# Cross attention on Trainium2: quarter-array masks, paired score products, and one exponential for two PSUM banks

## The chip, the cores and the metric

One core of one Trainium2 chip. Its engines run side by side and are tied by semaphores: TensorE (PE, matrix products into PSUM; PEld its weight loads), VectorE (DVE), ScalarE (ACT), GpSimd (POOL) and SyncE (SP, which issues most of the DMAs). The metric is the device time of one execution in microseconds (us), lower is better.

## The reference, cut to what matters

The kernel is a gated block: one cross attention of 256 queries over 1601 keys for each of 16 batch rows, and six layers of local attention with a feed-forward part. The change touches the cross attention only:

```python
qh = split_heads(layernorm(x) @ w_q + b_q)      # 16 heads of 8, 256 queries
kh = split_heads(ctx @ w_k + b_k)               # 1601 keys
vh = split_heads(ctx @ w_v + b_v)
scores = einsum('bhqd,bhkd->bhqk', qh, kh) / sqrt(8)
scores = where(mask, -1e9, scores)              # mask: per batch row, query and key
out = einsum('bhqk,bhkd->bhqd', softmax(scores), vh)
x = x + tanh(g) * (out @ w_o + b_o)
```

## The kernel before

`build` runs `cross_phase` (all 16 rows), then `ffn_phase` (the six layers). In `cross_phase` every engine has its own program, written out by hand in one function `iteration(cur, nxt, prev, base)` each; an iteration computes the scores of row `cur`, prepares the operands of row `nxt` and finishes row `prev`. The 16 heads go in four groups `q` of four heads; a group has KT = 13 key tiles `kt` (12 of 128 keys, one of 65). So a row has 52 steps (q, kt), and the order of the work inside a step is the order of the code.

Float32 accuracy on bfloat16 products: K and Q are split into three bfloat16 parts, which are laid in 72 partitions of `k_op` (one buffer for each group) and `q_op`, so that one product over 72 rows sums the wanted part products; three more rows add the negated maximum of the query.

One step on PE (lines of the kernel before):
- the max units (L736, tile `b_s`, two buffers of two banks): the group after next is scored ahead, to find each query's maximum. 16 units a group stand in 13 steps, one or two to a step. An even unit has keys 0 to 1023 (512 and 512 columns), an odd one 1024 to 1600 (512 and 65). VectorE adds the mask and takes the maximum (L509);
- the masks and scores of this step (L750, L754, tiles `b_e0`, `b_e1`): for each half `i` (two heads) the transposed mask is brought in by a product with the identity, 512 columns, and the two heads' scores of 256 columns are added. Each half has a bank, and waits only for the exponential of its own bank in the step before;
- the value products of the step before (L656, `b_pv`): four heads in four 32-column parts of the array;
- where the table `uses` says so, one more product into the bank `b_p`: in group 0 sums, K projection ("k"), output projection and means; in group 1 Q projection ("q") and V projection ("v", L688); in every group at kt = 7 the transposes of the maxima ("max").

ACT takes the exponential of each half (L436, 512 columns, `eT`), and between them the copies that split K and Q (L445, L451, L455), and at kt = 9 of each group three DMA issues that bring the negated maxima into `q_op` (L480), after POOL has split them. SP has one list of DMAs (L264 `k_op`, L319 `q_op`, and others), each behind its waits. When VectorE has copied a group's value sums (L631), the group is done.

## Time and profile before

| | us |
|---|---|
| three runs, median (lowest to highest) | 5792.77 (5790.32 to 5793.39) |
| the profiled execution, own time | 5784.99 |
| its span in the trace | 5783.2 |
| busy in the span: PE, ACT, DVE, POOL | 5490.1, 3995.5, 3631.9, 2653.2 |

The cross attention fills the first 1980 us or so, the layers the rest. A row of a timeline gives the start, the length (of a merged run of the same instruction, with the tail of the last product), the engine, the line, the tiles and the count. A matmul's record is longer than the time it holds PE; what it holds is read from one start to the next. A float32 product is two passes, so two records.

### The profile page before, as it was taken

Reading aid. Unit: us, or ns where it says so; the run is one execution under the profiler, and the core shown is the slowest. Engines: PE = TensorE matmul, PEld = TensorE weight load, DVE = VectorE, ACT = ScalarE, POOL = GpSimd, SP = SyncE. Lnnn points to the kernel's source line nnn. Section 1 sums busy time; section 2 is a strip of 40 time slices with the busy share of each in tenths; the row PEclk is TensorE's granted clock in tenths of the full one; section 3 lists DMA queues with packets and bytes.
Section 4 is the critical chain, followed back from the end, with each engine's and each line's share of the span. In section 5 each row is a group of like instructions: output and inputs, shape, how many; then the busy total and the mean of one; then the engine's idle time right before and its main releaser. Section 6 shows DMA issues by size and latency. Waiting matters only on the chain.

```text
span 5783.2 us, 146589 instructions
## 1 busy us (share of the span) xinstructions
PE 5490.1 (95%) x51848; PEld 3278.6 (57%) x51848; DVE 3631.9 (63%) x8009; ACT 3995.5 (69%) x10790; POOL 2653.2 (46%) x2284
## 2 busy tenths in 40 slices
PE   5999999999999789999999999999999999999997
PEld 2444444444444356666666666666666666666665
DVE  3666776677667456666666666666666666656664
ACT  2555555555555478787887778787888788878885
POOL 2211221112211166656665666666666666665663
PEclk9999999999999899999999999999999999999999
DMA  3232222222332133333333333333333333333332
GB/s 85 61 71 74 57 73 67 74 64 66 74 75 63 54 103 97 100 104 108 97 100 99 108 100 101 94 109 103 102 93 108 104 104 93 97 115 103 93 98 89
DMA packets 144825, 517.35 MB, mean 89 GB/s; under 512 B 29884, under 2 KB 46140, under 8 KB 125676
## 3 DMA queue, kind: packets, MB, share of 16 engines
q1 hardware_dynamic: 142572, 507.58, 31.0%
q8 instruction: 427, 7.00, 0.5%
q14 instruction: 290, 2.38, 0.1%
q10 hardware_dynamic: 1536, 0.40, 0.0%
HBM read 224.98 MB, written 30.68 MB: 44 GB/s over the span
## 4 chain that ended last, share of the span: by engine, by line
PE 44%; ACT 12%; issue 6%; DVE 2%; POOL 1%; DMA 0%; SPq 0%; ACTq 0%; DVEq 0%; POOLq 0%
PE b_qk L1442 9%; PE b_c L1483 6%; PE b_pt L1381 5%; PE b_o L1401 5%; ACT probs L1144 5%; PE b_sc L1369 4%; PE b_nv L1417 3%; PE b_qk L1453 3%; PE b_sc L1360 2%; ACT L1183 2%; ACT L79 2%; PE b_c L1513 2%; PE b_nv L1513 1%; ACT ln_n L1109 1%; PE b_c L1488 1%
## 5 line engine op out<-in xcount | busy, mean ns | idle before, releaser
L436 ACT ACTIVATE eT<-b_e 128x512 f32<-128x512 f32 (+1 forms) x1664 | 903.2, 594 | 871.5 <-PE b_e L754 751.2
L1144 ACT ACTIVATE probs<-b_sc,nb,rq 128x96 f32<-128x96 f32 (+1 forms) x3072 | 1322.5, 449 | 8.7 <-DVE nb L1277 7.5
L509 DVE CUSTOM_DVE_ANT_0 junk<-b_s,mq 128x1024 bf16<-128x1024 f32 (+1 forms) x1024 | 998.9, 990 | 373.3 <-PE b_s L736 359.1
L1068 POOL TENSOR_TENSOR probs<-probs,rsums 128x512 f32<-128x512 f32 (+1 forms) x768 | 717.2, 934 | 666.4 <-DVE rsums L1213 665.9
L1268 DVE TENSOR_REDUCE b_sc<-b_sc 128x4 f32<-128x512 f32 (+1 forms) x768 | 486.1, 633 | 837.6 <-PE b_sc L1369 837.5
L1131 ACT ACTIVATE probsT<-b_pt 128x512 f32<-128x512 f32 x768 | 455.9, 594 | 579.7 <-PE b_pt L1381 579.7
L1442 PE MATMUL b_qk<-xs,weights 128*128 128x256 f32 x3072 | 740.3, 384 | 59.5 <-ACT sq L1158 31.8
L750 PE MATMUL b_e<-mk,identb 128*128 128x512 bf16 (+1 forms) x1664 | 636.7, 383 | 20.6 <-ACT eT L436 19.9
L1144 ACT ACTIVATION_READ_ACCUMULATOR probs<-b_sc,nb,rq 128x1 f32 x3072 | 645.9, 210 | 0.0
L754 PE MATMUL b_e<-q_op,k_op 75*128 75x256 bf16 (+1 forms) x3328 | 639.8, 273 | 0.0
L1442 PEld LDWEIGHTS b_qk<-xs,weights 128*128 128x128 f32 x3072 | 556.4, 191 | 144.9 <-issue 74.5
L1401 PEld LDWEIGHTS b_o<-probsT,v 128*64 128x64 f32 x9216 | 373.0, 137 | 453.3 <-issue 453.3
L1247 DVE TENSOR_TENSOR rot_s<-b_qk,rot_tab 128x512 f32<-128x512 f32 x768 | 525.3, 684 | 127.2 <-PE b_qk L1442 114.7
L1037 POOL TENSOR_TENSOR kT<-kT,rot_p 128x1024 f32<-128x1024 f32 x192 | 454.6, 2368 | 306.1 <-DMA rot_p<-rot_s 302.5
L1401 PE MATMUL b_o<-probsT,v 128*64 128x64 f32 (+1 forms) x9216 | 515.7, 247 | 34.2 <-DVE oT L1205 26.9
L736 PE MATMUL b_s<-k_op,q_op 72*128 72x512 bf16 (+1 forms) x2048 | 504.0, 343 | 27.2 <-DVE smax L509 13.7
L1158 ACT ACTIVATE sq<-b_qk 128x512 f32<-128x512 f32 x768 | 439.1, 599 | 125.1 <-DVE kT L1253 65.5
L656 PE MATMUL b_pv<-eT,vx 128*9 128x256 f32 x6656 | 518.1, 383 | 2.8 <-ACT eT L436 2.8
L1381 PE MATMUL b_pt<-ident,probs 128*128 128x128 f32 x3072 | 504.0, 287 | 1.1 <-POOL probs L1068 1.1
L1045 POOL TENSOR_TENSOR kT<-kT,rkb 128x1024 f32<-128x1024 f32 x192 | 452.1, 2355 | 110.8 <-DMA rkb<-rk_scr 110.8
L1037 POOL TENSOR_TENSOR qT<-qT,rot_p 128x1024 f32<-128x1024 f32 x192 | 453.0, 2359 | 89.5 <-DMA rot_p<-rot_s 70.4
L754 PEld LDWEIGHTS b_e<-q_op,k_op 75*128 75x128 bf16 (+1 forms) x3328 | 332.4, 100 | 252.5 <-issue 5.2
(133 smaller groups left out, 8348.8 us busy)
## 6 DMA issues: line engine op xcount, KB each, us to landing
rot_p<-rot_s SPq DMA_DIRECT2D x768, 256.0 KB, 2.4
rkb<-rk_scr SPq DMA_DIRECT2D x192, 512.0 KB, 6.4
k_op<-k_scr SPq DMA_DIRECT2D x192, 300.2 KB
v<-v SPq DMA_DIRECT2D x192, 256.0 KB, 3.6
k_scr<-kp SPq DMA_DIRECT2D x48, 400.2 KB, 3.5
weights<-in_ffn_w SPq DMA_DIRECT2D x27, 512.0 KB, 5.0
ctxT<-in_ctx SPq DMA_DIRECT2D x17, 800.5 KB, 8.7
q_op<-q_scr SPq DMA_DIRECT2D x144, 64.0 KB
```

What stands on the lines that cost most here:

```text
L436: nc.scalar.activation(eT[0:n, g % 2, i * 512:(i + 1) * 512], b_e[i][0:n, :], ACT.Exp).then_inc(s["e_ready"], 1)
L509: nc.vector.tensor_tensor_reduce(junk[:, half, 0:n], b_s[u % 2][:, 0:n], mq[:, p, qt, half * 1024:half * 1024 + n], 1.0, LOWEST, ALU.add, ...
L656: last = nc.tensor.matmul(b_pv[32 * h:32 * h + DK + 1, 0:S], vx[0:n, p, kt, 4 * q + h, :], eT[0:n, g % 2, h * S:(h + 1) * S], start=(kt == ...
L750: nc.tensor.matmul(b_e[i][0:n, :], identb[0:n, 0:n], mk[0:n, p, kt, :].unsqueeze(1).to_broadcast([n, 2, S]), start=True, stop=False, skip_ ...
L754: last = nc.tensor.matmul(b_e[i][0:n, j * S:(j + 1) * S], k_op[q][0:MROW + 3, 2 * i + j, kt * P:kt * P + n], q_op[0:MROW + 3, p, 4 * q + 2 ...
L1037: nc.gpsimd.tensor_tensor(dst, dst, rot_p[:, i % 2, :].rearrange("p (j t) -> p j t", j=4), ALU.add).then_inc(s["sum_ready"], 1)
L1068: nc.gpsimd.tensor_tensor(pu, pu, rsums[:, u % 2, :].unsqueeze(2).to_broadcast([P, 4, w]), ALU.mult).then_inc(s["pn_ready"], 1)
L1144: last = nc.scalar.activation(probs[:, t, k % 2, 2 * e + h, c0:P], b_sc[:, 512 * e + h * w:512 * e + (h + 1) * w], ACT.Exp, bias=nb[:, k % ...
L1247: nc.vector.tensor_tensor(per_block(rot_s[:, q % 2, 512 * (i % 2):512 * (i % 2 + 1)]), per_block(src), rot_tab[:, tab + 1, :].unsqueeze(1) ...
L1381: last = nc.tensor.transpose(b_pt[:, i * P:(i + 1) * P], probs[:, t, u % 2, i, :], ident[:, :])
L1401: last = nc.tensor.matmul(b_o[r, o0 + q0:o0 + q1], v[:, p, tile, vc], probsT[:, u % 2, c + q0:c + q1], start=True, stop=True, skip_group_c ...
L1442: last = nc.tensor.matmul(b_qk[:, 512 * (i % 2) + x * S:512 * (i % 2) + (x + 1) * S], weights[:, c0:c0 + P], xs[:, p, :], start=True, stop ...
```

## The change

- Max units: a unit is now two products of 401 columns, over 64 rows each: one on partitions 0 to 63, one on 64 to 127 of the operands `k_s`, `q_s`, which hold 64 of the 72 part rows, twice, with different keys. Unit parity chooses the keys 0 to 400 and 800 to 1200, or 400 to 800 and 1200 to 1600.
- Masks: where a tile has 128 keys, four products of 64 rows by 64 columns of the array, 512 columns each. For the second half the keys of a tile are taken 64 later (64 keys are appended, the first ones again), so that the two halves use different quarters; the V projection follows with two products of half the columns for each key tile.
- One exponential of 1024 columns over both banks of `b_e` in place of two of 512. It counts two on its semaphore, and the masks of the next step wait for both.
- `k_op` has two buffers for four groups; `k_s` has two. The list of DMAs on SP is written anew: ten loads of `k_s` a group, 16 of `q_s` a row.
- The rows of ones are filled by VectorE instead of DMAs.

```diff
-        k_op = [sb(f"k_op{i}", [P, 4, KEYS], BF16) for i in range(4)]
+        k_op = [sb(f"k_op{i}", [P, 4, KEXT], BF16) for i in range(2)]
+        k_s = [sb(f"k_s{i}", [P, 4, S_KEYS], BF16) for i in range(2)]
+        q_s = sb("q_s", [P, 2, HX, S], BF16)
...
-        b_e = [ctx.enter_context(nc.psum_tensor(f"b_e{i}", [P, 512], F32)) for i in range(2)]
+        b_e = ctx.enter_context(nc.psum_tensor("b_e", [P, 2, 512], F32))
...
+            def load_ks(b, p, q):
+                src = k_scr[p].rearrange("c (d h) k -> (c d) h k", d=DK)[:, 4 * q:4 * q + 4, :]
+                for tile in range(2):
+                    keys = slice(S_HALF * tile, S_HALF * tile + S_KEYS)
+                    for a in range(3):
+                        r = DH * tile + 16 * a
+                        sp.dma_start(k_s[q % 2][r:r + 16, :, :], src[0:16, :, keys]).then_inc(ks_in[q % 2], 16)
+                    for a in range(2):
+                        r = DH * tile + 48 + 8 * a
+                        sp.dma_start(k_s[q % 2][r:r + DK, :, :], src[16:24, :, keys]).then_inc(ks_in[q % 2], 16)
...
                 if cur:
+                    sp.wait_ge(s["s_done"], count("s_done", cur[0], 48))
+                    sp.wait_ge(s["e_done"], count("e_done", cur[0], 4 * KT))
                 if nxt:
                     b, p = nxt
+                    load_ks(b, p, 0)
+                    sp.wait_ge(s["qscr_in"], count("qscr_in", b, 48))
+                    load_qs(p)
+                if cur:
+                    load_k(*cur, 3)
...
-                            for i in range(2):
-                                act.wait_ge(s["e_done"], count("e_done", b, 2 * g + i + 1))
-
-                                act.wait_ge(s["pv_done"], count("pv_done", b, g - 1))
-                                nc.scalar.activation(eT[0:n, g % 2, i * 512:(i + 1) * 512], b_e[i][0:n, :],
-                                                     ACT.Exp).then_inc(s["e_ready"], 1)
+                            act.wait_ge(s["e_done"], count("e_done", b, 2 * g + 2))
+
+                            act.wait_ge(s["pv_done"], count("pv_done", b, g - 1))
+                            nc.scalar.activation(eT[0:n, g % 2, :], b_e[0:n, :, :].rearrange("p i n -> p (i n)"),
+                                                 ACT.Exp).then_inc(s["e_ready"], 2)
...
-                            last = nc.tensor.matmul(b_p[0:n, t * P:(t + 1) * P], ctxT[:, k0:k0 + n],
-                                                    w_sb[:, XW_V:XW_V + P], start=True, stop=True)
+                            wv = w_sb[:, XW_V:XW_V + P].rearrange("p (g i e) -> p g i e", g=4, i=2)
+                            to = b_p[0:n, t * P:(t + 1) * P].rearrange("p (g i e) -> p g i e", g=4, i=2)
+                            for i2 in range(2):
+                                last = nc.tensor.matmul(to[:, :, i2, :], ctxT[:, k0 + TURNED * i2:k0 + TURNED * i2 + n],
+                                                        wv[:, :, i2, :], start=True, stop=True)
...
                                 for c in range(2):
-                                    k0 = half * 1024 + c * 512
-                                    n = min(512, KEYS - k0)
-                                    last = nc.tensor.matmul(b_s[u % 2][:, c * 512:c * 512 + n],
-                                                            q_op[0:MROW, p, 4 * sq + h, qt * P:(qt + 1) * P],
-                                                            k_op[sq][0:MROW, h, k0:k0 + n], start=True, stop=True)
+                                    r = slice(c * DH, (c + 1) * DH)
+                                    last = nc.tensor.matmul(b_s[u % 2][:, 512 * c:512 * c + CHUNK],
+                                                            q_s[r, p, 4 * sq + h, qt * P:(qt + 1) * P],
+                                                            k_s[sq % 2][r, h, 400 * half:400 * half + CHUNK],
+                                                            start=True, stop=True)
...
+                            if n == P:
+
+                                pe.wait_ge(s["e_ready"], count("e_ready", b, 2 * g))
+                                for i in range(2):
+                                    for to in range(2):
+                                        frm = (to + i) % 2
+                                        r, ro = slice(frm * DH, (frm + 1) * DH), slice(to * DH, (to + 1) * DH)
+                                        nc.tensor.matmul(b_e[ro, i, :], identb[r, r],
+                                                         mk[r, p, kt + (i and to), :].unsqueeze(1).to_broadcast([DH, 2, S]),
+                                                         start=True, stop=False, skip_group_check=True)
```

PE in group 1, step kt = 3: its max unit (`b_s`), masks and scores (`b_e`), the value products (`b_pv`) and the bank of the value projection behind them (`b_p`). Before:

```order
L736 MATMUL b_s1<-k_op2,q_op 128x512
L736 MATMUL b_s1<-k_op2,q_op 128x65
L750 MATMUL b_e0<-mk,identb 128x512
L754 MATMUL b_e0<-q_op,k_op1 128x256 x2
L750 MATMUL b_e1<-mk,identb 128x512
L754 MATMUL b_e1<-q_op,k_op1 128x256 x2
L656 MATMUL b_pv<-eT,vx 9x256 x4
L688 MATMUL b_p<-w_sb,ctxT 128x128 x4
```

Now:

```order
L769 MATMUL b_s1<-k_s0,q_s 128x401 x2
L790 MATMUL b_e<-mk,identb 64x512 x4
L802 MATMUL b_e<-q_op,k_op1 128x256 x4
L687 MATMUL b_pv<-eT,vx 9x256 x4
L722 MATMUL b_p<-w_sb,ctxT 128x4x16 x8
```

The second half's mask has moved ahead of the first half's scores: the masks of both halves stand together behind one wait for ACT (`e_ready`), all four score products behind them, and the projection has twice the products at half the width.

SP, from the parts of Q written out (`q_scr`) to the next masks (`m8`), a row in the middle. Before:

```order
L310 DMA q_scr<-qp 128x256 [waits qlo_ready,start_in]
L310 DMA q_scr<-qp 128x256 x2
L319 DMA q_op<-q_scr 8x4096 [waits start_in,e_done,qscr_in]
L319 DMA q_op<-q_scr 8x4096 x8
L264 DMA k_op1<-k_scr 24x6404 x3
L264 DMA k_op2<-k_scr 24x6404 [waits e_done,start_in]
L264 DMA k_op2<-k_scr 24x6404 x2
L255 DMA ctxT<-in_ctx 128x1601 [waits vx_ready,start_in]
L258 DMA m8<-in_mask_q 128x3202 [waits mk_ready,mq_ready,start_in]
```

Now, the first rows of the same stretch:

```order
L343 DMA q_scr<-qp 128x256 [waits qlo_ready]
L343 DMA q_scr<-qp 128x256 x2
L280 DMA k_s0<-k_scr 16x4x801 [waits e_done,s_done,kscr_in]
L280 DMA k_s0<-k_scr 16x4x801 x2
L283 DMA k_s0<-k_scr 8x4x801 x2
L280 DMA k_s0<-k_scr 16x4x801 x3
L283 DMA k_s0<-k_scr 8x4x801 x2
L286 DMA q_s<-q_scr 8x4096 [waits qscr_in]
L286 DMA q_s<-q_scr 8x4096 x15
L272 DMA k_op1<-k_scr 24x6660 x3
L263 DMA ctxT<-in_ctx 128x1665 [waits vx_ready]
L280 DMA k_s1<-k_scr 16x4x801 [waits e_done,s_done]
```

Between the parts of Q and the next load of `k_op` stand now 26 loads of the max units' operands, and they wait for the scores of group 1 (`e_done`); `q_op` itself has moved behind the start of group 3.

## Rows read from the trace of the kernel before

**Rows 1.** Page, part 1: busy us (share of the span) xinstructions.

```profile
PE 5490.1 (95%) x51848; PEld 3278.6 (57%) x51848; DVE 3631.9 (63%) x8009; ACT 3995.5 (69%) x10790; POOL 2653.2 (46%) x2284
```

**Rows 2.** Groups by form, 200 to 1800: busy us, mean ns | idle before, releasers.

```profile
L436 ACT ACTIVATE eT<-b_e 128x512 f32<-128x512 f32 x1301 | 706.1, 595 | 647.9 <-PE b_e L754 543.1 <-issue 53.6 <-PE b_pv L656 49.3
L509 DVE CUSTOM_DVE_ANT_0 junk<-b_s,mq 128x1024 bf16<-128x1024 f32 x434 | 530.7, 1223 | 210.3 <-PE b_s L736 200.1 <-DVE smax L588 7.2 <-issue 2.8
...
L509 DVE CUSTOM_DVE_ANT_0 junk<-b_s,mq 128x577 bf16<-128x577 f32 x433 | 327.9, 757 | 78.8 <-PE b_s L736 76.6 <-DVE smax L509 0.2
...
L445 ACT ACTIVATE kf<-b_p,vec 128x512 f32<-128x512 f32 x42 | 28.9, 687 | 40.3 <-PE b_p L681 40.3
...
L445 ACT ACTIVATE kf<-b_p,vec 128x65 f32<-128x65 f32 x14 | 4.4, 316 | 3.8 <-PE b_p L681 3.8
```

**Rows 3.** Timeline of PE, group 2: start us, us, line, xcount.

```profile
884.02 0.41 PE L736 MATMUL b_s<-k_op,q_op 72*128 72x512 bf16 x2
884.27 0.38 PE L750 MATMUL b_e<-mk,identb 128*128 128x512 bf16 x1
884.49 0.38 PE L754 MATMUL b_e<-q_op,k_op 75*128 75x256 bf16 x2
...
884.93 0.38 PE L754 MATMUL b_e<-q_op,k_op 75*128 75x256 bf16 x2
885.24 0.62 PE L656 MATMUL b_pv<-eT,vx 128*9 128x256 f32 x8
885.79 0.61 PE L736 MATMUL b_s<-k_op,q_op 72*128 72x512 bf16 x2
886.24 0.38 PE L750 MATMUL b_e<-mk,identb 128*128 128x512 bf16 x1
```

**Rows 4.** Timeline of ACT, same stretch.

```profile
884.91 1.08 ACT L436 ACTIVATE eT<-b_e 128x512 f32<-128x512 f32 x2 [1.14 <-PE b_e L754]
```

**Rows 5.** Timeline of VectorE: copies of value sums, ends of groups 0 to 2.

```profile
844.38 0.42 DVE L631 COPY u<-b_pv 128x256 f32<-128x256 f32 x1 [0.51 <-PE b_pv L656]
...
873.99 0.42 DVE L631 COPY u<-b_pv 128x256 f32<-128x256 f32 x1 [0.51 <-PE b_pv L656]
...
899.82 0.42 DVE L631 COPY u<-b_pv 128x256 f32<-128x256 f32 x1 [0.51 <-PE b_pv L656]
```

**Rows 6.** Timeline of PE, second phase: quarter products.

```profile
3002.28 0.30 PE L1360 MATMUL b_sc<-lmask,identb 64*64 64x256 bf16 x4
3002.38 0.63 PE L1369 MATMUL b_sc<-kT,qT 64*64 64x128 f32 x16
```

**Rows 7.** Timeline of ACT, group 0, another row.

```profile
709.54 1.54 ACT L451 ACTIVATE kp<-kf 128x1601 bf16<-128x1601 f32 x1
...
717.73 1.80 ACTq L480 DMA_DIRECT2D q_op<-mp  x3
719.63 1.08 ACT L436 ACTIVATE eT<-b_e 128x512 f32<-128x512 f32 x2 [3.82 <-issue]
```

**Rows 8.** Timeline of PE there: mask released by ACT.

```profile
720.77 0.39 PE L750 MATMUL b_e<-mk,identb 128*128 128x512 bf16 x1
```

**Rows 9.** Timeline of PE, second phase: one-column products.

```profile
2107.86 1.40 PE L1504 MATMUL b_nv<-par,weights 128*128 128x1 f32 x12
```

**Rows 10.** Timeline of PE, group 1: a bank of the value projection.

```profile
855.72 1.16 PE L688 MATMUL b_p<-w_sb,ctxT 128*128 128x128 f32 x8
```

**Rows 11.** Timeline of SP: issues of the q_op loads.

```profile
871.67 3.03 SPq L319 DMA_DIRECT2D q_op<-q_scr  x9
```

**Rows 12.** Windows: us, busy by engine, PEclk, DMA share, GB/s.

```profile
871.60:887.10 15.50, 15.50 (x132) 6.56 (x131) 10.15 (x23) 8.48 (x17) 0.00 (x0) 1.00 0.60 99
924.50:930.50 6.00, 6.00 (x44) 2.60 (x36) 3.81 (x9) 2.43 (x5) 0.00 (x0) 1.00 0.80 177
```

**Rows 13.** Windows of the first row, same columns.

```profile
122.70:126.20 3.50, 0.08 (x3) 0.02 (x2) 1.91 (x4) 0.67 (x2) 0.71 (x2) 1.00 0.01 2
127.40:141.00 13.60, 13.60 (x61) 5.03 (x54) 4.52 (x10) 5.91 (x11) 5.89 (x2) 0.50 0.47 145
```

More of the change, by code:

```diff
@@ L52 @@
 KT = -(-KEYS // P)
+TURNED = DH
+KEXT = KEYS + TURNED
+CHUNK = 401
+S_HALF = 800
+S_KEYS = S_HALF + 1
+MASKED = 4 * CHUNK
 TURN = 7
@@ new lines, in load_q_parts, with load_qs @@
+            def load_q_parts(dst, r, p, a, done):
+                sp.dma_start(dst[r:r + DK, p, :, :], q_scr[p, a].rearrange("(d h) q -> d h q", d=DK)
+                             ).then_inc(s[done], 16)
+            def load_qs(p):
+                for tile in range(2):
+                    for a in range(3):
+                        for c in range(2):
+                            load_q_parts(q_s, DH * tile + 16 * a + DK * c, p, a, "qs_in")
+                    for a in range(2):
+                        load_q_parts(q_s, DH * tile + 48 + DK * a, p, a, "qs_in")
@@ L268, in _, with load_q @@
+            def load_q(p):
+                for a in range(3):
+                    for c in range(3):
+                        load_q_parts(q_op, 24 * a + DK * c, p, a, "qop_in")
             load_ctx(0)
             load_masks(0)
-            sp.wait_ge(set_pool, N_SETX)
-            for i in range(4):
-                sp.dma_start(k_op[i][MROW:MROW + 3, :, :], onesr[:, :].unsqueeze(1).to_broadcast([3, 4, KEYS])
-                             ).then_inc(ones_in, 16)
+            sp.wait_ge(set_dve, N_SETD)
```

141 lines of the change are left out of this document (75 added, 66 removed).

## The prediction

> All times are microseconds (us). A **step** is one key tile of one head group: 13 steps to a group, 4 groups to a batch row, 16 rows, 832 steps. F is the start of a step's mask products on TensorE (PE).
>
> **What bounds the kernel now.** I read the page's busy shares first: PE 95%, no other engine over 69% [rows 1]. Then the groups by form, for the length of each operation [rows 2], and last PE's own timeline in the middle of a row [rows 3], where the reader is to see a gapless order: max products 884.02, mask 884.27, score pair 884.49, second mask, second pair 884.93, value products 885.24, max products 885.79, next mask 886.24. That step took 1.97, and each piece starts when the one before has streamed. A 512-column mask takes 0.22, a pair of 256-column products 0.22, so the two halves take 0.88. From the last pair to the value products 0.31 pass, 0.22 of it streaming: 0.09 is the change from full tiles to 32-column tiles. Value products with the change back take 0.55, a max unit of 1024 keys 0.45, one of 577 keys 0.25 (884.02 to 884.27). ScalarE (ACT) works 1.08 of such a step [rows 4] and waits for PE. So PE's own work sets the time, and an exponential ends well before PE comes back to its bank, since each half has a bank. The four groups of a row take, between copies of the value sums, 29.6 for group 1 and 25.8 for group 2 [rows 5]; group 0, with most side work, is the longest.
>
> **The change, part by part.**
>
> *Two max products at a time* (code L769): a unit was 512+512 or 512+65 columns one after the other, 0.45 or 0.25. Now it is 401 columns on each 64-row half, together: 401 of 512 columns' 0.22 = 0.17. That both halves run together is shown by the second phase, whose 64*64 products do: four masks of 256 columns start at 3002.28, and the next products start 0.10 later, the time of one [rows 6]. Saved: 0.08 to 0.28 a unit. VectorE's reduction: 1024 columns 1223 ns, 577 columns 757 ns [rows 2], so 1.04 ns a column and 0.99 for 802 columns; a pair of units costs the same as before.
>
> *Quarter masks* (L790): two masks of 0.22 become four quarters in 0.21, by [rows 6]. Saved 0.22.
>
> *Tile shapes*: PE changed shape twice a step, now four times (64-row, 64*64, full, 32-column). At 0.09 to 0.12 each, two more cost 0.20. One of the four, quarters to full tiles, lies between mask and scores.
>
> *One exponential of 1024 columns* (ACT, L465): 512 columns take 595 ns; the slope from 65 to 512 columns out of the same memory is (687-316)/447 = 0.83 ns a column [rows 2], so 1024 take 1.02. Two of 512 took 1.08 together. ACT saves 0.06, but the masks of the next step write both banks, so now they wait until the whole exponential has ended, and the exponential waits for all four score products. The two engines alternate where they overlapped. The loop, from F to F: quarter masks 0.21, shape change 0.10, three score products 0.33 with 0.01 for stagger, from the start of the fourth to ACT's start 0.31 (pair at 884.49, so its second at 884.60; ACT at 884.91 [rows 3, 4]), exponential 1.02, and from ACT's end to PE's start 0.06 (ACT 719.63+1.08 = 720.71, mask 720.77 [rows 7, 8]). Sum **2.04**.
>
> PE's own path, F to F, is now: masks and scores 0.76, change 0.10, value products and change 0.55, max unit 0.17, change 0.10: 1.68 with one unit, 1.85 with two. So in every step without side work the loop through ACT is longer than PE's work: all that the first two parts save lies beside an exponential. A plain step was 0.88+0.09+0.55 and its max units: 1.77 with the short one, 1.97 with the long one, 2.22 with both; 1.99 on the mean of group 2 (25.83/13 [rows 5]).
>
> Sums per row:
> - Group 2: 12 steps of 2.04, one of 65 keys (full-tile masks one after the other) at 2.14, and the three ACT DMA issues of the maxima, 1.80 [rows 7]. They begin during step 9's exponential, when POOL has split the maxima, and outlast it; the next exponential is some 0.3 late (an estimate: 0.4 of the 1.02 gone at their begin, against a gap of 1.02 to the next). 26.9 against 25.8: +1.1. Group 3 has the same steps; its last is in the seam below: +0.7.
> - Row seam: the last value products of a row wait for the last exponential, and the first step has no value products to fill ACT's time. From the same pieces: 2.87+2.04 against about 2.5+1.3: +1.0.
> - Group 1: eight plain steps +1.1; the q bank -0.4 (PE-bound); the value projection (L722), each matmul now two of half width with the same weights. Half the columns do not halve it: twelve one-column passes on 128x128 float32 weights took 1.40, 0.11 each [rows 9], as much as a 128-column pass does (1.16 for 8, with the tail of the last [rows 10]). So 16 passes, +0.9 for each of three full banks, less 0.2 saved elsewhere in these PE-bound steps, and +0.1 for the short bank: +2.1. Together +2.8.
> - Group 0: ten steps hold a bank and stay bound by PE: 1.68 or 1.85 plus 0.10 for one more change plus the bank, against 1.78 to 2.22 plus the bank, near -1.0 together. Against it stands the chain in its middle: the first split of K on ACT at 709.54, POOL's subtraction and the maxima after it, DMA issues 717.73, exponential 719.63 [rows 7]: 10.1 that don't shrink (1665 for 1601 keys: +0.2), and the second split of 1.6 behind an exponential that now must end first, +0.6. About +0.1.
>
> 5.7 a row, 16 rows: **+91**. An error of 0.05 in the loop moves this by about 30.
>
> *Loads.* The max products get their own operands, k_s and q_s. For the next row's group 0 both are issued when group 1's scores are done: ten k_s loads (2 x 64 x 4 x 801 x 2 bytes = 0.82 MB) and behind them on SP's queue 16 q_s loads of 64 KB (1.05 MB). The first max unit that needs them stands seven steps into group 2: 7 x 2.04 + 0.1, plus 1.41 from the last mask to that unit, less 1.2 from the last mask of group 1 to its scores' end: 14.6. Before, nine q_op loads and three of k_op, 1.5 MB, went out one behind the other from 871.67 [rows 11], and 99 GB/s moved until 887.1 [rows 12]. At that rate 1.87 MB take 18.9, so PE waits 4.3, of which 0.3 was the step's slack: 4.0 in 15 rows, **+60**. Bounds: three k_op loads alone went at 177 GB/s [rows 12]; all at that rate is 10.6, and no wait. If the mix's k_op loads (0.92 MB) went at 177 too, 5.2 of the 15.4, its q loads (0.59 MB) took 10.2, 58 GB/s; then 4.6 for k_s and 18 for q_s make 22.7, a wait of 8.1 and 7.8 past the slack: +117. I take the mix as a whole, the nearest row: both sorts on one queue. Behind the waiting max unit stand the scores of step 7, so ACT and then the row wait too. The k_op loads for groups 1 to 3, now two buffers for four, have 13 steps (26) each for 0.92 MB and hide behind them; without that cover they'd cost 6 a group. The stores of the row before are moved behind two of these loads on SP; the next to wait for them is VectorE a row later.
>
> *Clock.* PE idle for 3.5 at 122.7 was followed by 13.6 at a granted 0.50 (1.2 GHz), with PE never idle [rows 13]; a steady stretch has 1.00 (2.4 GHz) [rows 12]. A wait of 4 in each row can bring that. At half clock PE's path doubles to 3.4, over the loop: in 13.6 four steps instead of 6.7, 5.4 lost. Bounds 0 and 5.4 a row; the middle, 2.7 in 15 rows, **+41**.
>
> *Start and rest.* Seven more q loads before the first max unit, 0.46 MB at 99 GB/s: +5. The ones' DMAs give way to VectorE fills before the first product, beside loads: nothing. The second phase is untouched.
>
> Sum: 91+60+41+5 = +197 on the profiled execution's own 5785.0; the median of the runs shown is 7.8 above that: **5990**.
>
> **The rivals.**
> 1. *The loads land in time* (25%): for it the 177 GB/s of k_op alone; against it that q_op came in the mix at half that rate. Then no wait and no half clock: 5785+91+5+8 = 5889.
> 2. *PE stays the bound, faster than before* (10%): if the loop through ACT ran under PE's path, plain steps would fall to 1.72 on the mean, 34 a row at -0.27, with the value projection still +2: about -8 a row, 5670; with a load wait of 6.6 (seven shorter steps to hide it) about 5770. It decides at a loop of 1.72, that is an exponential of 0.70 for 1024 columns. The slope of 0.83 ns speaks against it; for it only that the start at 0.31 and the release at 0.06 come from few places.
> 3. *The quarters do not run together* (7%): in [rows 6] each row half of the array writes a bank of its own (L1360), while here each bank gets both row halves (L790). If such pairs took turns, masks take 0.43 and both paths grow by 0.21 in 48 steps a row: +161, 6150.
>    The Trainium skill, "TensorEngine Tiling (Array Packing)", Gotcha 1 under Restrictions and Gotchas, says that different row tiles cannot access the same PSUM bank at once; by that rule rival 3 would hold, and no row here shows such a pair.
> 4. *Break-even* (6%): loop and waits at their low ends, within 0.2%.
>
> That the two max products run one after the other would change little: 0.17 more on a path with 0.36 of slack.
>
> **How the numbers follow.** Forecast 52%, 5930 to 6110: its own bounds are the load wait (0 to 117) and the clock (0 to 81). The range of 8 in 10 takes rival 1 with its loop error: 5860 to 6110; it leaves out rivals 2, 3 and 4. 0.2%, about 12 us, is what a measurement of this kernel can tell from no change. Faster 0.11, same 0.05, slower 0.84.
>
> **What would show it.** After: exponentials of 1024 columns at 1.02, about 2.04 from start to start in groups 2 and 3; PE idle before the masks, released by ACT, some 0.3 in plain steps; four mask products starting within 0.01; 16 passes of 0.11 in a value bank; PE waiting for DMA once a row in the middle of group 2, and a granted clock of 0.50 behind it. Wrong if plain steps take under 1.9 (rival 2), or over 2.2 with masks in two pairs (rival 3), or if PE never waits for k_s or q_s (rival 1).

## The result, and the profile after

The changed kernel takes **6197.0 us** (median of 4 runs, 6191.8 to 6202.1) against 5792.4 beside it: ratio **1.070**, 95% interval 1.068 to 1.072, so 405 us slower. The forecast was 5990 with a range of 5860 to 6110: the sign was right, the time was 87 us beyond the range.

Page, part 1, then part 2's row of the granted clock (slices of 155 us; the first 15 are the cross attention), against [rows 1]:

```profile
PE 5608.5 (91%) x53800; PEld 3203.1 (52%) x53800; DVE 3642.5 (59%) x8011; ACT 3950.5 (64%) x9958; POOL 2659.2 (43%) x2283
...
PEclk9888888998898896999999999999999999999999
```

TensorE (PE) is busy 118 us longer, though the change takes columns off its max products and masks: at the halved clock each operation takes longer, as the lines below show. A plain step of the changed kernel, PE's timeline, against [rows 3]:

```profile
961.43 0.34 PE L769 MATMUL b_s<-k_s,q_s 64*128 64x401 bf16 x2
962.11 0.41 PE L790 MATMUL b_e<-mk,identb 64*64 64x512 bf16 x4 [0.34 <-ACT eT L465]
962.45 0.61 PE L802 MATMUL b_e<-q_op,k_op 75*128 75x256 bf16 x4
963.00 0.62 PE L687 MATMUL b_pv<-eT,vx 128*9 128x256 f32 x8
963.55 0.52 PE L769 MATMUL b_s<-k_s,q_s 64*128 64x401 bf16 x4
964.24 0.41 PE L790 MATMUL b_e<-mk,identb 64*64 64x512 bf16 x4 [0.18 <-ACT eT L465]
```

ScalarE's (ACT's) timeline of the same stretch, against [rows 4]:

```profile
961.03 1.02 ACT L465 ACTIVATE eT<-b_e 128x1024 f32<-128x1024 f32 x1 [1.09 <-PE b_e L802]
961.24 1.80 ACTq L509 DMA_DIRECT2D q_op<-mp  x3
963.17 1.02 ACT L465 ACTIVATE eT<-b_e 128x1024 f32<-128x1024 f32 x1 [1.11 <-PE b_e L802]
```

Masks to masks 2.13. The reader sees the alternation: PE's masks wait for ACT in every step, and ACT waits 1.1 of every 2.1 for PE's scores. The four quarter masks start within 0.01 of each other and together take 0.41.

Where the row waits for the loads of k_s and q_s (group 2, step 6 to 7), PE's timeline:

```profile
916.18 0.62 PE L687 MATMUL b_pv<-eT,vx 128*9 128x256 f32 x8
924.75 0.52 PE L769 MATMUL b_s<-k_s,q_s 64*128 64x401 bf16 x2 [7.95 <-issue]
925.21 0.64 PE L790 MATMUL b_e<-mk,identb 64*64 64x512 bf16 x4
925.78 1.04 PE L802 MATMUL b_e<-q_op,k_op 75*128 75x256 bf16 x4
```

SyncE's issues ahead of it, from the timeline (the answer to [rows 11]):

```profile
901.45 1.27 SPq L280 DMA_DIRECT2D k_s<-k_scr  x3
...
905.47 5.63 SPq L286 DMA_DIRECT2D q_s<-q_scr  x16
911.15 1.11 SPq L272 DMA_DIRECT2D k_op<-k_scr  x3
912.30 0.36 SPq L263 DMA_DIRECT2D ctxT<-in_ctx  x1
```

Windows there, with the columns of [rows 12]: q_s almost alone, q_s among others, PE's idle, and what follows it:

```profile
907.00:911.00 4.00, 3.40 (x36) 1.16 (x32) 2.69 (x7) 2.03 (x2) 0.00 (x0) 1.00 0.57 94
913.00:921.00 8.00, 3.45 (x36) 1.20 (x36) 3.08 (x7) 2.18 (x3) 0.00 (x0) 0.95 0.99 126
...
917.00:924.80 7.80, 0.04 (x2) 0.08 (x2) 0.27 (x3) 0.36 (x1) 0.00 (x0) 0.71 0.87 122
923.00:933.90 10.90, 9.14 (x56) 2.52 (x56) 3.42 (x7) 2.62 (x3) 2.48 (x5) 0.50 0.45 110
```

PE stands idle 7.95; q_s is complete 23 us after the first k_s issue. While q_s is almost alone in flight (907 to 911, with the last of k_s until 909) the DMA engines are 57% busy; from 913 on they are full, but k_op and the next row's context, issued behind q_s, share them. Behind the wait the granted clock is 0.50, and the quarter masks take 0.64 for 0.41, the scores 1.04 for 0.61.

A second stretch at half clock does not stand behind a wait for loads: it is in group 0, where ACT waits for the split maxima and issues their three transfers. PE's timeline of after:

```profile
855.78 0.52 PE L769 MATMUL b_s<-k_s,q_s 64*128 64x401 bf16 x4
858.20 0.41 PE L790 MATMUL b_e<-mk,identb 64*64 64x512 bf16 x4 [1.90 <-ACT eT L465]
858.54 0.86 PE L802 MATMUL b_e<-q_op,k_op 75*128 75x256 bf16 x4
859.33 1.04 PE L687 MATMUL b_pv<-eT,vx 128*9 128x256 f32 x8
```

The window behind it, same kernel:

```profile
858.80:875.80 17.00, 17.00 (x90) 5.33 (x87) 6.92 (x15) 6.62 (x10) 6.00 (x2) 0.50 0.59 104
```

PE idles 1.90, then runs 17.0 us at 0.50. In the kernel before the same place had a shorter idle and kept its clock; PE's timeline of before:

```profile
836.04 0.85 PE L736 MATMUL b_s<-k_op,q_op 72*128 72x512 bf16 x4
837.87 0.39 PE L750 MATMUL b_e<-mk,identb 128*128 128x512 bf16 x1 [0.98 <-ACT eT L436]
```

The window around it, before:

```profile
837.00:842.00 5.00, 4.13 (x33) 1.89 (x33) 3.57 (x8) 4.42 (x7) 2.20 (x1) 1.00 0.01 2
```

In rows 1 to 14 this idle is 0.97 to 1.00 in the kernel before, and the clock never falls behind it; after the change it is 1.89 to 1.93, and the clock falls in 13 of the 14 rows. Which part of the change lengthens it is read from e13 to e15 below.

For the comparison of kernels I use one number more, the **row at full clock**: for each of the 52 steps of a row, the median, over rows 1 to 14, of those from exponential to exponential in which the granted clock was 1.00 throughout; summed. Before: 117.6, equal to the row as it ran. After: 125.5 (two steps, always at half clock or waiting, put at 2.12), and the row as it ran 143.1. So of 25.5 more a row, **7.9** is the new order of work, **8.4** the load wait (step 6 of group 2 takes 10.5 on the mean, for 2.12), and what is left, **9.2**, is put down to the half clock, in which PE spent 31.5 us of each row.

A few executions ran over 1.5% longer than the fastest of their kernel, at a lower granted clock, and are left out of all times here; the only trace of e16 is of such an execution, so no rows of e16 are used.

### The profile page after: what moved, and what is told of

Read it like the earlier page. It is cut to its first block, busy times and chain, and to the rows that moved or that the text cites. A ratio compares the mean times of both kernels' runs of the same rounds, so it can differ in the third digit from the quotient of the medians.

```text
span 6196.2 us, 149644 instructions
## 1 busy us (share of the span) xinstructions
PE 5608.5 (91%) x53800; PEld 3203.1 (52%) x53800; DVE 3642.5 (59%) x8011; ACT 3950.5 (64%) x9958; POOL 2659.2 (43%) x2283
## 4 chain that ended last, share of the span: by engine, by line
PE 41%; ACT 12%; issue 5%; DVE 2%; POOL 1%; DMA 0%; SPq 0%; ACTq 0%; DVEq 0%; POOLq 0%
PE b_qk L1490 9%; PE b_c L1531 6%; PE b_pt L1429 5%; PE b_o L1449 5%; ACT probs L1192 4%; PE b_sc L1417 3%; PE b_nv L1465 3%; PE b_qk L1501 3%; PE b_sc L1408 2%; ACT L1231 2%; ACT L86 2%; PE b_c L1561 2%; PE b_nv L1561 1%; ACT ln_n L1157 1%; PE b_c L1536 1%
## 5 line engine op out<-in xcount | busy, mean ns | idle before, releaser
L465 ACT ACTIVATE eT<-b_e 128x1024 f32<-128x1024 f32 (+1 forms) x832 | 851.7, 1024 | 1348.7 <-PE b_e L802 1264.4
L539 DVE CUSTOM_DVE_ANT_0 junk<-b_s,mq 128x802 bf16<-128x802 f32 x1024 | 998.4, 991 | 538.8 <-PE b_s L769 516.3
L1490 PE MATMUL b_qk<-xs,weights 128*128 128x256 f32 x3072 | 742.1, 385 | 57.6 <-ACT sq L1206 31.5
L802 PE MATMUL b_e<-q_op,k_op 75*128 75x256 bf16 (+1 forms) x3328 | 573.8, 297 | 0.0
L687 PE MATMUL b_pv<-eT,vx 128*9 128x256 f32 x6656 | 564.6, 414 | 9.3 <-ACT eT L465 9.3
L387 POOL CAST mp<-mneg 4x256 bf16<-4x256 f32 x64 | 27.7, 433 | 1124.6 <-DVE mneg L554 1124.6
L790 PE MATMUL b_e<-mk,identb 64*64 64x512 bf16 x3072 | 342.9, 436 | 176.6 <-ACT eT L465 164.4
L769 PE MATMUL b_s<-k_s,q_s 64*128 64x401 bf16 x2048 | 347.5, 367 | 145.0 <-issue 134.1
## 6 DMA issues: line engine op xcount, KB each, us to landing
k_scr<-kp SPq DMA_DIRECT2D x48, 416.2 KB, 10.5
```

Source lines behind the costliest of these rows:

```text
L465: nc.scalar.activation(eT[0:n, g % 2, :], b_e[0:n, :, :].rearrange("p i n -> p (i n)"), ACT.Exp).then_inc(s["e_ready"], 2)
L539: nc.vector.tensor_tensor_reduce(junk[:, half, :].rearrange("p (c n) -> p c n", c=2), b_s[u % 2][:, :].rearrange("p (c n) -> p c n", c=2)[ ...
L687: last = nc.tensor.matmul(b_pv[32 * h:32 * h + DK + 1, 0:S], vx[0:n, p, kt, 4 * q + h, :], eT[0:n, g % 2, h * S:(h + 1) * S], start=(kt == ...
L802: last = nc.tensor.matmul(b_e[0:n, i, j * S:(j + 1) * S], k_op[q % 2][0:MROW + 3, 2 * i + j, k0:k0 + n], q_op[0:MROW + 3, p, 4 * q + 2 * i ...
L1490: last = nc.tensor.matmul(b_qk[:, 512 * (i % 2) + x * S:512 * (i % 2) + (x + 1) * S], weights[:, c0:c0 + P], xs[:, p, :], start=True, stop ...
```

## The experiments

All times are medians of 3 to 5 runs; the ratio is to runs of the kernel before on the same chip (medians 5784 to 5792). "Fed" is the form of the loads of e13, which the text comes to.

| run | what it is | us | ratio, 95% | row | at full clock | us at half clock a row |
|---|---|---|---|---|---|---|
| after | the change | 6197 | 1.070 (1.068 to 1.072) | 143.1 | 125.5 | 31.5 |
| e1 | loads early | 6113 | 1.055 (1.051 to 1.059) | 137.7 | 126.4 | 25.4 |
| e6 | + maxima clear | 6052 | 1.048 (1.044 to 1.052) | 132.4 | 125.3 | 17.6 |
| e9 | e6, idle filled | 5973 | 1.031 (1.029 to 1.034) | 127.8 | 125.5 | 4.5 |
| e13 | paired products alone, fed | 5731 | **0.989 (0.988 to 0.991)** | 114.5 | 114.4 | 0 |
| e14 | e13 + merged exponential | 5992 | 1.036 (1.034 to 1.037) | 130.8 | 127.0 | 8.8 |
| e15 | e13 + quarter masks | 5843 | 1.011 (1.008 to 1.015) | 121.5 | 119.4 | 5.1 |
| e16 | e13 + both | 6043 | 1.043 (1.039 to 1.047) | | | |
| e17 | e16, idle filled | 5941 | 1.027 (1.025 to 1.028) | 126.5 | 125.5 | 2.3 |

### The load wait: e1, e6, e12

e1 moves one wait on SyncE (shortened):

```diff
-sp.wait_ge(s["e_done"], count("e_done", cur[0], 4 * KT))
 load_ks(nxt row, 0); wait q_scr; load_qs(nxt row)
+sp.wait_ge(s["e_done"], count("e_done", cur[0], 4 * KT))
 load_k(cur, 3)
```

> The changed kernel with one thing moved: on SyncE, the 10 loads of k_s for the next row's group 0 and the 16 loads of q_s no longer stand behind the wait for the end of score group 1 (e_done); only the reload of k_op does. Load theory: step 6 to 7 of group 2, now 10.6 us from exponential to exponential, falls to 2.1, and the four half-clock steps behind it (3.3, 2.8, 2.6, 2.6) to 2.1; the row falls by 8.5 + 3 = 11.5 us from 143, times 15 rows = 170: about 6025 us. Rival, the wait only moves (the q_s loads still land 22 us after issue, or push k_op's reload past its need at group 3): the row falls by under 4 us, 6140 us or more. Clock theory by itself: the 14 to 20 us half-clock stretch that follows the load wait goes, the one after the K split (17 us) stays.

Measured 6113: half of what was expected. The wait of group 2 went (its step 6 is 2.12), but another came, PE by group, e1:

```profile
L790 PE MATMUL b_e<-mk,identb 64*64 64x512 bf16 x3072 | 341.1, 434 | 221.4 <-ACT eT L465 157.0 <-DMA q_op<-mp 62.8 <-issue 0.2
```

62.8 us for the maxima's rows (q_op<-mp, 2 KB each, 10.9 in the changed kernel): they go out at step 9 of each group and now find the bulk loads ahead of them. e6 keeps them clear:

```diff
 load_ks(nxt row, 0)
+sp.wait_ge(s["mrow_in"], count("mrow_in", cur[0], 48 * 3))
 load_qs(nxt row)
...
+sp.wait_ge(s["mrow_in"], count("mrow_in", cur[0], 48 * 4))
 load_ks(nxt row, 1)
```

> The changed kernel with SyncE's order changed so that no bulk load stands in the queue while the rows of maxima go out: k_s of the next group 0 at once after its buffer is free, q_s only when the maxima of group 2 have landed (mrow_in), k_s of group 1 when those of group 3 have; k_op and q_op as before. With the early loads alone TensorE's masks waited 62.8 us for q_op<-mp in place of the 128 us for k_s and q_s. Contention theory (the small transfer of the maxima waits behind 26 bulk loads): that wait falls under 10 us, step 12 of group 1 goes from 6.4 to 2.2 and the half clock behind it goes; the row falls by about 6 us, 6113 - 6 x 15 = about 6020. Rival, the q_s loads become late again: group 2's step 6 stays above 4 us, 6080 or more.

Measured 6052, the wait for mp 10.1, group 2's step 6 2.12: as the contention theory had it, with 32 of the expected 93 us missing. e12 keeps the changed kernel's order and only changes how q is laid out for its loads (the edit in words):

```diff
-for c in range(3): store qp[:, c] to q_scr[p, c]
+for c in range(9): store qp[:, c // 3] to q_scr[p, c]
-q_s: 16 loads of 8 partitions; q_op: 9 loads of 8
+q_s: 8 loads of 16 partitions; q_op: 3 loads of 24
```

> The changed kernel with its own order on SyncE; only the form of the q loads differs: q_scr holds each of the three q pieces three times (9 stores of 64 KB for 3), so that q_s comes in 8 loads of 16 partitions for 16 of 8, and q_op in 3 of 24 for 9 of 8. Bytes of q_s and q_op are the same. In the changed kernel the DMA engines were 54 to 60 per cent busy while q_s alone was in flight (907 to 911), its 128 packets of 8 KB taking 0.76 us each. Theory (a load of 8 partitions keeps 8 of the 16 DMA engines busy): q_s takes 128 / 16 x 0.76 = 6.1 us where it took some 16, the wait of group 2's step 6 falls from 8.5 to at most 1, the half clock behind it goes: 6197 - 11 x 15 = about 6030. Rival, the rate hangs on packets in flight whatever the partitions (one load of 16 copies spread over its outermost dimension was slower): no change, 6197, or slower by the six more stores.

Measured 6160 (ratio 1.065, 1.062 to 1.067), far from the 6030 expected. PE by group, the max products of after, then max products and masks of e12:

```profile
L769 PE MATMUL b_s<-k_s,q_s 64*128 64x401 bf16 x2048 | 347.5, 367 | 145.0 <-issue 134.1 <-DVE smax L539 10.9
...
L765 PE MATMUL b_s<-k_s,q_s 64*128 64x401 bf16 x2048 | 348.2, 367 | 51.3 <-issue 40.4 <-DVE smax L535 10.9
L786 PE MATMUL b_e<-mk,identb 64*64 64x512 bf16 x3072 | 344.9, 439 | 196.2 <-ACT eT L461 162.7 <-DMA q_op<-mp 32.6
```

A window of e12 while q_s is loaded:

```profile
1018.00:1022.00 4.00, 3.33 (x36) 1.25 (x36) 2.69 (x7) 2.05 (x2) 0.00 (x0) 1.00 1.06 136
```

The wait before the max products (listed as issue) falls from 134.1 in the changed kernel to 40.4. Of these, 14.2 and 10.2 are at the start of the program, so the rows lose 2.0 each where they lost 8.0, and the DMA engines are full where they were 57% busy. So the loads of 8 partitions were most of why q_s was late.

The Trainium skill, "DMA: Bandwidth & Descriptors", section "Why a DMA increments its semaphore by 16 and not by 1", says that a transfer runs on the largest number of engines up to 16 that divides the outermost dimension of its source and of its destination, always the lowest-numbered ones: that makes 8 of 16 for a load of 8 partitions. The traces agree: 57% with 8 partitions, full with 16.

Little of it reached the end: the masks' wait for the maxima grew by 21.7 over the kernel, and the shorter wait was still followed by half clock (29.7 us a row).

### The half clock: e9

e9 is e6 with work added that nothing reads, where PE idles in group 0; it leaves nothing out.

```diff
+if prev and (q, kt) == (0, 11):
+    pe.wait_ge(s["lcy_ready"], count("lcy_ready", prev[0], 1))
+    for _ in range(9):
+        nc.tensor.matmul(b_p[:, :], identb[:, :], mk[:, p, 0:2, :], start=True, stop=True)
```

> As the first of this call, plus nine products of 512 columns that nothing reads (into b_p, after its reader is done) ahead of the quarter masks of step 11 of group 0, where TensorE stands idle 1.9 us while ScalarE waits for the maxima and issues their transfers. They add 1.9 us of TensorE work to 15 rows and leave out nothing. Clock theory (the 17 us at half clock that begin there are brought on by TensorE standing idle): those stretches go, steps 11 and 12 of group 0 and 0 and 1 of group 1 fall from 4.4, 4.1, 3.0, 4.5 to 2.2, 2.3, 2.1, 2.5 in the rows that had them, 3 to 5 us a row on average: 45 to 75 us less than the first of this call. Rival, the half clock comes from how much work TensorE does, or at times of its own: no change, or up to 1.9 x 15 = 28 us more.

Measured 5973, 79 us less for some 30 us more work. PE's timeline of e6, which idles there:

```profile
1052.55 0.41 PE L794 MATMUL b_e<-mk,identb 64*64 64x512 bf16 x4 [1.90 <-ACT eT L469]
```

The window behind it, e6:

```profile
1053.30:1070.40 17.10, 17.10 (x88) 5.21 (x86) 6.92 (x15) 6.89 (x10) 5.99 (x2) 0.50 0.60 110
```

PE's timeline of e9, with the idle filled:

```profile
903.31 2.12 PE L790 MATMUL b_p<-mk,identb 128*128 128x512 bf16 x9
905.35 0.41 PE L798 MATMUL b_e<-mk,identb 64*64 64x512 bf16 x4
905.70 0.61 PE L810 MATMUL b_e<-q_op,k_op 75*128 75x256 bf16 x4
```

The window behind it, e9:

```profile
906.50:923.50 17.00, 15.99 (x148) 7.28 (x140) 11.30 (x23) 9.16 (x14) 7.20 (x4) 1.00 0.72 136
```

The same 17 us hold 88 of PE's products at 0.50 and 148 at 1.00. In rows 1 to 14 of e6 the clock falls behind this idle in 12 rows, in e9 in none, and the row at full clock is the same (125.3 and 125.5). Nothing but the idle stretch was changed, so the idle brought the half clock on, and the half clock cost the time.

### The parts, with early loads: e2, e3, e4

Three kernels on e1's loads. Two exponentials (e2, e3) and full masks (e3, e4; with them TURNED = 0, no keys taken 64 later, and the V projection in whole halves), both edits shortened:

```diff
-nc.scalar.activation(eT[0:n, g % 2, :], b_e[0:n, :, :], ACT.Exp)   # waits for e_done 2g + 2
+for i in range(2):
+    nc.scalar.activation(eT[0:n, g % 2, i * 512:(i + 1) * 512], b_e[0:n, i, :], ACT.Exp)   # 2g + i + 1
```

```diff
-four quarter masks after e_ready 2g
+nc.tensor.matmul(b_e[0:n, i, :], identb[0:n, 0:n], mk[0:n, p, kt, :] twice)   # each ahead of its two scores
```

> As the run with early loads, but the one exponential of 1024 columns is two of 512 again, each with its own wait and release; the quarter masks still come as four together after both. Alternation theory (the merged exponential makes TensorE and ScalarE take turns): the plain step goes from 2.12 to about 1.98 us, since the first exponential starts after two scores and not four, and pays 0.17 more work; some 36 plain steps a row x 0.14 x 16 = 80 us less than the early loads alone, about 5945. Rival, TensorE's own work sets the step: no change, 6025. Rival, the extra 0.17 of ScalarE counts in full: 2.29 a step, 6120.

Measured 6058 (1.047, 1.045 to 1.048). The plain step at full clock is 1.91 for 2.12, as the alternation theory says (1.98 expected), but the maxima's wait grew to 87.6 and PE spent 31.7 us a row at half clock: 55 of 80 us.

> Only the paired products of the maxima are left of the change (with early loads): two exponentials of 512, two full masks of 128 rows, no doubled 64 keys, the V projection in whole halves. Theory: TensorE stays the engine that sets the step, and each of the 64 units of a row saves a product of 512 or 577 columns, about 0.2 us where TensorE is full: plain steps 1.97 to 1.83, the row 117.6 to about 111, 5792 - 6 x 15 = about 5690. Rival, ScalarE's chain takes over at once (two exponentials 1.2, release, mask, score): steps stay 1.95, 5780. Rival, the half clock comes with the idle that is won: a loss of 3 us a row or more, 5820 or above.

Measured 5816 (1.005, 1.003 to 1.006): slower than before, though plain steps are 1.81. The masks waited 51.4 for the maxima's rows.

> As the one before (paired products, full masks, early loads), but with the one exponential of 1024 columns: the pair shows the merged exponential alone with full masks, and against the run with early loads it shows the quarter masks alone. Alternation theory: the step is mask, mask, four scores, exponential in turn: 2.12 - 0.31 (the four quarters and their change of shape) + 0.42 (two masks) = 2.23 us, 36 x 0.11 x 16 = 60 us above the early loads alone, about 6085, and some 400 above the two exponentials. Rival, the merged exponential is not what costs (loads and clock are): within 60 us of the run with two exponentials.

Measured 6026 (1.041, 1.039 to 1.043): 210 above two exponentials, plain steps 2.21 (2.23 expected). But it lies **under** the quarter masks (e1) by 87, against the expected 60 above: at full clock the two rows are equal (127.0 and 126.4), and with quarter masks PE spent 25.4 us a row at half clock, with full ones 10.2. The maxima were waited for as well, 62.8 against 40.9 over the kernel. What the quarter masks saved on PE was lost to these two.

### The parts with no load late: e7, e10, e11, then e13 to e17

To separate the parts from the loads I needed loads in time under a faster loop. Three kernels missed that. e7 is e3 with e6's order.

> The paired products of the maxima alone (two exponentials of 512, two full masks, whole V projection), with the same SyncE order as the run before. The kernel with early loads lost 2.3 us a row at the row's end and 0.7 at the end of group 1 to q_op<-mp (51.4 us in all). Contention theory: both go, the row falls from 119.6 to about 116.5, 5816 - 3 x 15 = about 5770, a little under the kernel before. Rival, loads late instead: 5800 or above. If the half clock at the row's start goes as well: 5750.

Measured 5842 (1.009, 1.007 to 1.011), slower than e3: the shorter steps leave q_s less time, step 6 of group 2 takes 5.5 on the mean, and the max products waited 48 us for it over the rows. The maxima's wait halved only, to 25.7.

e10 and e11 load a q piece or a k_op group to all its partitions at once, from a source repeated by a stride of zero (`part.unsqueeze(0).to_broadcast([n, ...])`).

> The paired products of the maxima alone (two exponentials, full masks) with SyncE's order that keeps the maxima clear, and the loads of q and of k_op made wider: a q piece goes to its 16 or 24 partitions in one load instead of two or three loads of 8 partitions, a k_op group in one load of 72 partitions. The same bytes in 10 + 3 + 4 loads a row where there were 16 + 9 + 12. In the kernel with that order q_s started 883.7 and was late by 3.6 us a row at step 6 of group 2 (5.4 us for 1.8), the DMA engines being only 23 to 48 per cent busy in its first 6 us. Theory (a load of 8 partitions does not fill the DMA engines): q_s lands some 4 us or more earlier, step 6 falls to 1.8 and step 7 to 2.1, the row end from 3.7 to 2.6: 120.6 to about 115, 5841 - 5.5 x 15 = about 5760, faster than the kernel before by 0.4 per cent. Rival, the DMA engines are filled by bytes, not by shape: no change, 5840.

> The same with SyncE's order of the plain early loads (q_s as soon as its scratch is written, nothing waits for the maxima). With narrow loads it gave 5816 and lost 2.3 us a row at the row's end and 0.7 at the end of group 1 to q_op<-mp. Theory of width: the bulk loads clear before the maxima go out, the row falls from 119.6 to about 116: 5765. Rival, the maxima wait behind bytes whatever their shape: 5816 again.

Measured 6046 (1.044, 1.042 to 1.046) and 6044 (1.044, 1.042 to 1.046): both expectations fell. Windows from e10 while PE waits for q_s:

```profile
988.00:992.00 4.00, 0.00 (x0) 0.00 (x0) 0.54 (x3) 0.07 (x1) 0.00 (x0) 0.95 0.19 77
992.00:996.00 4.00, 0.00 (x0) 0.00 (x0) 0.00 (x0) 0.00 (x0) 0.00 (x0) 0.50 0.19 71
```

19% of the DMA engines is three of sixteen, and the sources were repeated two and three times. By the same section of the Trainium skill, "DMA: Bandwidth & Descriptors", such a load runs on two or three engines, since the repeated dimension is the outermost one of its source. That agrees with the 19%, but it was not tried by itself here. e12 and e13 repeat the q pieces in memory instead. e13 joins that layout to e7, and holds the mask loads back behind the maxima (what each of the two is worth was not measured apart):

> The paired products of the maxima alone (two exponentials, full masks), the loads kept clear of the maxima as before, the mask loads held back in the same way, and q in 16 and 24 partition loads. With narrow q loads it gave 5841 and lost 3.6 us a row at step 6 of group 2, 1.2 at the row's end, and some half clock. Theory: both go, row 120.6 to about 115, 5841 - 5.5 x 15 = about 5760, 0.5 per cent under the kernel before. Rival, the gain of the paired products (0.15 a step on 25 steps) is lost elsewhere whatever the loads do: 5790 or above.

Measured **5731, 1.1% faster than before** (0.988 to 0.991): the best kernel of this study. PE by group, e13:

```profile
L785 PE MATMUL b_e<-mk,identb 128*128 128x512 bf16 (+1 forms) x1664 | 647.3, 389 | 30.8 <-ACT eT L467 29.0 <-DMA q_op<-mp 1.8
```

PE's timeline of a plain step, e13:

```profile
879.70 0.34 PE L768 MATMUL b_s<-k_s,q_s 64*128 64x401 bf16 x2
879.97 0.39 PE L785 MATMUL b_e<-mk,identb 128*128 128x512 bf16 x1
880.20 0.38 PE L790 MATMUL b_e<-q_op,k_op 75*128 75x256 bf16 x2
880.42 0.38 PE L785 MATMUL b_e<-mk,identb 128*128 128x512 bf16 x1
880.64 0.38 PE L790 MATMUL b_e<-q_op,k_op 75*128 75x256 bf16 x2
880.95 0.62 PE L689 MATMUL b_pv<-eT,vx 128*9 128x256 f32 x8
881.50 0.52 PE L768 MATMUL b_s<-k_s,q_s 64*128 64x401 bf16 x4
```

PE is gapless in this step, the masks waited 1.8 us for the maxima in the whole kernel, and the clock does not fall once in rows 1 to 14. From here the other parts are added one at a time.

> The kernel with paired products and fed loads (5731, row 114.5 us), and only the merged exponential added: one of 1024 columns, full masks. Alternation theory: the plain step goes from 1.81 to 2.21 us on some 24 steps a row, the steps that wait for a projection bank by less; by the full-clock medians of the run with one exponential and full masks the row is some 126 us: 5731 + 11.5 x 16 = about 5915 with no half clock, up to 60 more if the K split's idle stretch brings it. Rival, the 210 us of the merged exponential were mostly late loads and half clock: under 5850.

> The same kernel with only the quarter masks added (with the doubled 64 keys and the V projection in half products that they need), two exponentials. By work alone: the plain step from 1.81 to 1.91 (the four quarters wait for both exponentials), the three V steps + 0.7 each: the row + 4, 5731 + 65 = about 5795. Clock theory: the half clock that the quarter masks showed with early loads (some 30 us a row at half, against 5 with full masks) stays in part although no load is late: 5840 to 5900. Rival, that half clock came from the late maxima alone: 5795.

> The whole change with fed loads. By the full-clock medians the row is 125.3 us, + 10.8 on 114.5: 5905 with no half clock; with one stretch of 17 us at half clock behind the K split in two rows of three, as the run with the maxima kept clear had it, 6030 to 6050. Theory (two parts): the quarter masks give back nothing of the merged exponential's cost, and take half clock on top: above the run with full masks and one exponential by 50 to 120 us. Rival (the quarter masks pay for themselves once loads are in time): at or below that run.

> The whole change with fed loads, and nine products of 512 columns that nothing reads ahead of the masks of step 11 of group 0, as in the earlier run with the idle stretch filled (5973, 79 us under its pair). Clock theory: the stretches behind the K split go again: 60 to 80 us under the run before it, about 5960. Rival, the earlier gain came by the loads' timing: no difference.

Measured 5992, 5843, 6043, 5941. e14 is a little above its 5915 to 5975; e15 lies where its clock theory put it; e16 is some 50 above e14, at the low end of its theory; and e17 wins more than the 60 to 80 expected. PE's timeline of a plain step of e14 (merged exponential, full masks):

```profile
982.29 0.35 PE L767 MATMUL b_s<-k_s,q_s 64*128 64x401 bf16 x2
982.97 0.39 PE L784 MATMUL b_e<-mk,identb 128*128 128x512 bf16 x1 [0.34 <-ACT eT L466]
983.20 0.38 PE L789 MATMUL b_e<-q_op,k_op 75*128 75x256 bf16 x2
983.42 0.38 PE L784 MATMUL b_e<-mk,identb 128*128 128x512 bf16 x1
983.64 0.38 PE L789 MATMUL b_e<-q_op,k_op 75*128 75x256 bf16 x2
```

With e13's other pieces unchanged, the mask now waits for ACT. The idle in group 0, step 11, PE's timelines of e13, e14 and e15:

```profile
812.38 0.39 PE L785 MATMUL b_e<-mk,identb 128*128 128x512 bf16 x1 [0.87 <-ACT eT L467]
...
905.42 0.39 PE L784 MATMUL b_e<-mk,identb 128*128 128x512 bf16 x1 [1.71 <-ACT eT L466]
...
873.73 0.41 PE L792 MATMUL b_e<-mk,identb 64*64 64x512 bf16 x4 [1.89 <-ACT eT L467]
```

The paired products do not lengthen this idle (0.98 before). It grows when the masks wait for both halves of the last exponential, by the merged exponential or by the quarter masks, and the quarter masks add 0.2 to the merged one's (1.71 to the 1.90 of after). The idle alone does not settle when the clock falls: behind the 1.9 it fell in 13 of 14 rows of after and in 5 of e15, behind the 1.7 in 13 of e14 and in 6 of e4. What else decides it stays open.

What follows from the four runs, in ratios to the kernel before (one per cent is 58 us):

- Paired max products: **-1.1%**, once loads are in time.
- The merged exponential on top: **+4.6%** (e13 to e14), 12.6 of the 16.3 us a row at full clock, so alternation by itself; the rest half clock.
- Quarter masks on e13: **+2.2%**, 5.0 of 7.0 a row at full clock: they wait for both exponentials, and the V banks take 3.64 for 2.90 in three steps.
- Both: +5.4%. With the merged exponential the quarter masks save 1.5 a row at full clock (127.0 to the 125.5 of e17), and still the kernel is 0.7% slower than e14; its mean granted clock is 0.961 to 0.971, that of e14 0.981 to 0.982.
- Idle filled in that last corner: **-1.6%** (e16 to e17, mean granted clock 0.983 to 0.987), the second pair that shows the clock's part.
- The changed kernel's own loads: +2.7% (e16 to after), with the half clock that came with them.

### A miss: e8

e8 is e6 with ScalarE's two waits exchanged:

```diff
-act.wait_ge(e_done 2g + 2); act.wait_ge(pv_done g - 1)
+act.wait_ge(pv_done g - 1); act.wait_ge(e_done 2g + 2)
```

> As the first of this call, but ScalarE waits for the value products (pv_done) first and for the scores (e_done) last, right ahead of the exponential. Theory: the 0.375 us from the last score's start to the exponential's start falls to the 0.31 of the kernel before, since the wait that ends last no longer is an instruction of its own; 0.065 x some 40 steps a row x 16 = 40 us less than the first of this call. Rival, the latency belongs to the scores and the release itself: no change, within 10 us.

Measured 6028 (1.045, 1.040 to 1.049), its pair e6 6052 (1.044 to 1.052): the intervals overlap, so no change is shown, and the plain steps, which should have shrunk, take 2.15 for 2.12. From first score to exponential it still takes 0.73 (0.72 in the changed kernel). The theory fell; with full masks (e14) the last pair stands at 983.64 and the exponential at 984.11, also 0.05 longer than the kernel before from its second product, so the extra goes with the merged exponential. Why stays open.

## Why the prediction was wrong

- **Bound and alternation: right.** PE was the bound, and after the change the two engines take turns. That one step's work could be read off the rows before held: e14's 2.21 is the same sum with two masks of 0.22 for the quarters and their change of shape.
- **The loop, 2.04: measured 2.12.** Masks to first score 0.34 for 0.31; first score to exponential 0.72 for 0.65; exponential 1.02 and release 0.05 as said. With that the row at full clock is +7.9 for +5.7: 126 us for 91.
- **Quarter masks together: right.** Rival 3 fell: both row halves write the same bank, and all four products start within 0.01 and take 0.41 (962.11, L790), where one full mask took 0.38 [rows 3].
  The Trainium skill, "TensorEngine Tiling (Array Packing)", Gotcha 1 under Restrictions and Gotchas, says that different row tiles cannot access one PSUM bank at once; the trace of after disagrees with that 0.41, and the measurement decides.
- **V banks: right.** 16 passes take 2.00 (883.70, L722) for 1.16 in [rows 10], +0.84 where 0.9 was said.
- **The load wait, 4.0 a row: measured 8.4.** This term failed in its size. I took the mixed rate of [rows 12], 99 GB/s. The bound I gave (7.8) came from q loads at 58 GB/s, which was nearer, and the row to be taken: q_s was all loads of 8 partitions, which leave DMA engines idle (57% busy; full in e12). The windows give the size that I missed: 94 GB/s for 1.05 MB of q_s is 11 us alone, after 7 for k_s and before any sharing. I also took q_s as the end of the queue; k_op and the context, issued behind it, shared the engines from 913 on. The loads took 23 us where I had 18.9. 126 us for 60.
- **The half clock, 2.7 a row: measured 9.2.** This is the step that failed in its mechanism. I counted one drop, behind the load wait, as the only row of before with a drop had an idle of 3.5 [rows 13], and put every other idle at nothing: "all that the first two parts save lies beside an exponential" is right for the length of a plain step, but the idle beside the exponential had a price. The trace of after has 36 stretches in 14 rows: behind the load wait, behind the 1.90 idle of group 0, and at the row's seam. Behind the 0.98 of before the clock never fell; with the 1.90 filled it fell there in no row (e9, e17). Most of the longer idle is the wait for both halves (0.89 in e13, 1.71 in e14); the quarter masks add 0.2 (1.90 in after), and the paired products none. 147 us for 41.
- 126 + 126 + 147 = 399 of the 405 measured, with rows 1 to 14 taken for all 16. The start, for which I had 5, cost 7.4: the first exponential comes at 101.2 for 93.8.

## What to carry to other kernels

Merging two operations into one is paid by whatever overlapped between the halves: ask what the other engine did during the first half, before counting the overhead saved. When an engine with a throttled clock becomes the one that waits, saved work on it can cost time, as the quarter masks did here; list every place where its idle would grow, not only the new wait. And price a new load by a row of the same shape, with all that stands behind it in the queue.

## What the runs showed of the hardware

- Nine products that nothing reads, 2.12 us in each row, made the kernel 79 us (e9) and 94 us (e17, by the ratios, give or take 25) faster, as the stretches at a granted 0.50 behind the idle went (17 us in the window of e6).
- With q_s in loads of 8 partitions the DMA engines were 57% busy (94 GB/s); in loads of 16 they were full (136 GB/s, e12); with a repeated source, 19% (71 GB/s, e10).
- Four 64x64 products, two of them into different partitions of one PSUM bank, started within 0.01 us and took 0.41, one full 128x128 mask 0.38.
- Three transfers of 2 KB cost TensorE 62.8 us of waiting over the kernel when bulk loads stood ahead of them, and 1.8 when these were held back (e1; e13, e14 and e17).
